# Order of TensorE's work in the odd slots of a software pipeline: projection ahead of turning the attention weights, values ahead of turning queries or keys

## What was changed

Only the order of TensorE's jobs in a slot changes. In even slots nothing changes place, since weights are turned and values taken in odd slots alone. In odd slots the order was: turn weights, project, turn queries or keys, out-projection and feed-forward jobs, values. It becomes: project, turn weights, values, turn queries or keys, out-projection and feed-forward jobs. What each job computes, the semaphores that it waits for and the orders of the other engines stay.

```diff
--- before.py
+++ after.py
@@ -392,12 +392,14 @@
                 for n in range(SLOTS):
                     if value_job(n) is not None:
                         value_rows(n, value_job(n))
+                    if n + 1 < BLOCKS:
+                        project(n + 1)
                     if group_job(n, PT_AT) is not None:
                         turn_weights(n, group_job(n, PT_AT))
-                    if n + 1 < BLOCKS:
-                        project(n + 1)
                     if group_job(n, SCORES_AT) is not None:
                         scores(group_job(n, SCORES_AT))
+                    if group_job(n, PT_AT) is not None:
+                        values(group_job(n, PT_AT))
                     if 0 <= n - TURN_AT < BLOCKS:
                         turn_queries_keys(n, n - TURN_AT)
                     k, q = divmod(n - OUT_AT, 4)
@@ -407,8 +409,6 @@
                         j, q = divmod(n - at, 8)
                         if q == 0 and 0 <= j < STEPS // 2:
                             what(j)
-                    if group_job(n, PT_AT) is not None:
-                        values(group_job(n, PT_AT))
 
             @block.scalar
             def _(act):
```

## What the kernel has to compute

```python
def attn_layer(x, Wqkv, qs, ksc, Wo):          # x: b, 1024, 128 tokens in this kernel, 16 heads of 64
    q, k, v = jnp.split(x @ Wqkv, 3, -1)
    q = l2norm(q) * qs
    k = l2norm(k) * ksc
    q = q * cos * scale + rotate_half(q) * sin * scale
    k = k * cos * inv + rotate_half(k) * sin * inv
    # windows of 32 queries see the window before and their own: 64 keys
    sim = jnp.einsum('bhwie,bhwje->bhwij', bq, bk2) * QK_SCALE
    attn = jax.nn.softmax(jnp.where(mask, -big, sim), -1)
    out = jnp.einsum('bhwij,bhwje->bhwie', attn, bv2)
    return out @ Wo

def ffn_layer(x, g, bln, W1, b1, W2, b2):
    xn = layernorm(x) * g + bln
    a, gate = jnp.split(xn @ W1 + b1, 2, -1)
    return a * jax.nn.gelu(gate) @ W2 + b2

for i in range(6):
    x = attn_layer(shift_tokens(x), ...) + x
    x = ffn_layer(shift_tokens(x), ...) + x
```

## Where the time went without the edit

| | |
|---|---|
| time, median of 3 runs | 3266.12 us (3264.56 to 3266.87) |
| profiled execution | 3276.38 us, span of its slowest core 3274.3 us |
| spans of the 8 cores | 3246.8 to 3274.3 us, mean granted clock 0.908 to 0.920 |
| busy: TensorE, VectorE, ScalarE, GpSimd | 2792.1, 2122.0, 1693.9, 1415.4 us |
| window 700 to 1000 us, inside a stack: TensorE, VectorE, ScalarE, GpSimd | 267.76, 225.11, 195.89, 209.23 us busy of 300, granted clock 1.00 |
| turning weights (L319), and queries or keys (L291), four matmuls each | 0.63 us, 0.63 to 0.66 us |
| values (L336), 64 matmuls | 1.14 us |
| copies out of TURN_PS by ScalarE (L451, L458, L464) | 0.59 us each |

### Its profile

How to read it: one execution, slowest core, us unless ns; L and a number is a source line. 1 busy time by engine, 2 the same in 40 slices (tenths; PEclk the granted TensorE clock), 3 DMA queues, 4 the chain that set the end, 5 groups by cost and what they waited for, 6 DMA issues and landing times. The chain is left out here.

```text
span 3274.3 us, 95297 instructions; the slowest of 8 cores (3246.8 to 3274.3 us)
## 1 busy us (share of the span) xinstructions
PE 2792.1 (85%) x39408; PEld 1876.9 (57%) x39408; DVE 2122.0 (65%) x3947; ACT 1693.9 (52%) x3013; POOL 1415.4 (43%) x1532
## 2 busy tenths in 40 slices
PE   6986899898989987899878888989898779858985
PEld 2444677666767764243356666766676534435773
DVE  5744776777777762977267777777777377254535
ACT  3354566666666652255556666666666434412221
POOL 1004766676776651000086767676766200022310
PEclk9897988999999996699879999999999889977876
DMA  1003222222222221000032223222322120010000
GB/s 49 2 2 97 61 67 75 66 76 79 75 73 74 61 61 44 1 2 1 32 92 62 73 69 84 77 82 64 90 54 61 42 65 1 5 63 7 2 2 7
DMA packets 88725, 163.48 MB, mean 50 GB/s; under 512 B 21092, under 2 KB 23599, under 8 KB 86888
## 3 DMA queue, kind: packets, MB, share of 16 engines
q1 hardware_dynamic: 88296, 157.40, 16.9%
HBM read 55.84 MB, written 0.52 MB: 17 GB/s over the span
## 5 line engine op out<-in xcount | busy, mean ns | idle before, releaser
L694 POOL TENSOR_TENSOR f_t<-f_t 128x512 f32<-128x512 f32 x384 | 489.6, 1275 | 396.3 <-DVE f_t L560 395.5
L1338 ACT ACTIVATE h_e<-banks 128x1024 f32<-128x1024 f32 (+1 forms) x288 | 281.7, 978 | 319.3 <-PE banks L1240 231.6
L708 POOL TENSOR_TENSOR f_qn<-f_t,f_rn 128x512 f32<-128x512 f32 x384 | 400.6, 1044 | 16.0
L1355 DVE TENSOR_REDUCE h_nm<-banks 128x1 f32<-128x512 f32 (+3 forms) x640 | 359.1, 603 | 69.6 <-PE banks L1278 42.3
L291 PE MATMUL banks<-c_ident,f_qn 128*128 128x128 f32 x1536 | 252.9, 289 | 103.1 <-ACT f_pt L464 92.4
L578 DVE TENSOR_REDUCE f_nm<-banks 128x8 f32<-128x512 f32 x192 | 132.4, 690 | 321.4 <-PE banks L309 321.2
L451 ACT COPY f_vt<-banks 128x512 f32<-128x512 f32 x192 | 112.9, 588 | 414.3 <-PE banks L284 413.8
L557 DVE TENSOR_TENSOR f_t<-banks,f_lt 128x512 f32<-128x512 f32 x384 | 259.9, 677 | 33.6 <-ACT f_sq L434 17.5
L291 PEld LDWEIGHTS banks<-c_ident,f_qn 128*128 128x128 f32 x1536 | 166.0, 143 | 200.9 <-issue 121.7
L1278 PE MATMUL banks<-h_ks,h_qs 128*128 128x512 bf16 (+3 forms) x640 | 244.8, 402 | 29.2 <-DVE h_nm L1355 15.4
L560 DVE TENSOR_TENSOR f_t<-banks,f_lt 128x512 f32<-128x512 f32 x384 | 261.3, 681 | 0.0
(11 more groups left out here) (256 smaller groups left out, 6034.6 us busy)
## 6 DMA issues: line engine op xcount, KB each, us to landing
f_v<-f_vt SPq DMA_DIRECT2D x576, 128.0 KB, 2.4
f_v<-f_vt SPq DMA_DIRECT2D x384, 64.0 KB, 2.0
f_wraw<-in_f_wa SPq DMA_DIRECT2D x60, 256.0 KB, 3.0
f_w<-in_f_w SPq DMA_DIRECT2D x12, 533.0 KB, 4.2
f_wo<-in_f_wo SPq DMA_DIRECT2D x12, 512.0 KB, 7.2
h_stack<-in_h_stack SPq DMA_DIRECT2D x3, 1536.0 KB, 8.5
f_k<-in_f_wa SPq DMA_DIRECT2D x2, 1536.0 KB, 7.8
h_tab<-in_h_tab SPq DMA_DIRECT2D x2, 1024.0 KB, 6.6
```

Source lines behind the costliest of these rows:

```text
L694: nc.gpsimd.tensor_tensor(T3[:, n % 3, :], T1[:, n % 2, :], T2[:, n % 2, :], ALU.add).then_inc(S["t3_done"], 1)
L708: nc.gpsimd.tensor_tensor(QN[:, m % 2, :].rearrange("p (h d) -> p h d", d=DH), T3[:, m % 3, :].rearrange("p (h d) -> p h d", d=DH), RN[:, ...
L1338: nc.scalar.activation(E[:, n % EBUF, :, :, c0:FT], ps[:, :, :, c0:FT], ACT.Exp, scale=scale).then_inc(S["exp_done"], 1)
L1355: nc.vector.tensor_reduce(out=NM[:, cq % 2, k, qt, h:h + 1], in_=ps[:, 0:w], axis=AX, op=ALU.max, negate=True).then_inc(S["job_done"], 1)
```

## Timing with the edit

New time over old: 1.0421, so slower.

| | before | after |
|---|---|---|
| median | 3265.61 us | 3403.8 us |
| ratio of the times | 1 | 1.0421 (95%: 1.04 to 1.0441) |
| span of the slowest core | 3274.3 us | 3403.2 us |
| spans of the 8 cores | 3246.8 to 3274.3 us | 3379.5 to 3403.2 us |
| mean granted clock of the 8 cores | 0.908 to 0.920 | 0.896 to 0.899 |

The changed kernel is 4.2% slower. Each of the eight cores is longer, by 126 to 142 us. The median of before is now over one more run. A ratio compares only the fast runs of two kernels, those in which the cores of neither die ran at a lower clock than the others, while the medians are over all runs, so in a few places the two differ.

The account below looks back on a forecast made before the run. The prediction took TensorE to set the pace in the two six-layer stacks. Nothing gained from the projection, +13 us, +5 us and about -12 us summed to +6 us, so 3272 us, range 3248 to 3290.

Parts of the forecast that it names:

- Step 1: Odd slots: projection moved ahead covers the first wait (89.6 us in all), but the second (103.1 us) grows: nothing gained.
- Step 2: Where gated matmuls fill the even slot, turning slips 0.8 us and its copy 0.27 us in 48 periods: +13 us.
- Step 3: After the release, values and turning change places; the next value rows wait some 0.1 us once a period: +5 us.
- Step 4: Odd slots: short waits ahead of variance, gates and down are now covered by the values, giving back about 12 us.

## Looking back

### Why the prediction was wrong

The prediction was 3272 us, 3248 to 3290; the kernel took 3403.8 us, a ratio of 1.0421.

**The main cause.** The changed order puts the values, 1.1 us of TensorE, ahead of the turning of queries or keys and of the feed-forward matmuls of the odd slots. In two of eight slots these start long chains on engines that work in order, and TensorE waits for their ends.

- Behind down, VectorE has about 6 us of jobs ahead of the score maxima. The down matmuls now come 1.1 us later against the next scores. The maxima, which were 0.56 us late behind the scores in the mean, are 1.67 us late, and TensorE waits 1.60 us in one piece ahead of the next values. Behind most such waits its clock then falls to half. This is most of the loss: slots 4 to 7 of the period of eight took 2.12 us more, about 102 us of the kernel.
- In the slot with the gates, the turning of the keys starts ScalarE's chain: its copy, a table load, three gelus, another table load, then the copy of the value rows. The next turning needs the bank that this last copy empties, 5.8 us after the first turning in both kernels. The values had filled part of that time; now they come ahead of it, and TensorE waits 1.22 us there, 55.3 us in all where it was 0.7 us. As TensorE was faster elsewhere in slots 0 to 3, the net is 0.57 us a period, about 27 us.

With the values put back to the end of the gates slot alone the ratio was 1.0265, and with them put back in the gates and the down slot 1.0039 (1.0 to 1.0078): these two slots of eight hold nearly the whole loss.

**Step 1, the projection hides the first wait but the second grows, nothing gained: right.** The projection moved alone gave a ratio of 0.9991 (0.9963 to 1.0018). The wait ahead of turning the weights went, and the wait behind it grew from 92.4 us to 188.6 us, against 181.3 us for both before. The row that told this ahead of time was the copy of the turned weights starting behind the exponential and not behind the turning.

**Step 2, the pair behind the gated matmuls slips by 0.27 us, +13 us: right in kind, too large.** With the projection moved alone that pair, slots 2 and 3, took 11.46 us where it was 11.38 us, 0.08 us in 48 periods, 4 us.

**Step 3, values and turning change places, which costs the value rows 0.1 us once a period, +5 us: right for the value rows, but this step failed in what it left out.** Waits of the value rows behind the copy of turned queries or keys went from 5.4 to 12.3 us. But the prediction followed the later turning only to the next value rows. Its copy also stands ahead of ScalarE's loads and gelus, and through them the turning of the next slot waits, 55.3 us. The traces before held the answer: the table load started 0.02 us behind that copy, the copy of the value rows right behind the second load at 946.72 us, and the turning that needs its bank at 947.45 us without a wait, 0.14 us behind the end of that copy. There was next to no slack, so 1.1 us of work taken out between the two turnings had to come back as a wait. That it is the turning, and not the gates, that holds up the chain in the changed kernel shows in the gelus, which started 0.64 us behind the end of the gates. With the turning put back ahead of the values, and the gates left behind them, the wait was 28.7 us, and it was then the gates for which the gelus waited.

**Step 4, the values now cover the waits ahead of variance, gates and down, -12 us: this step failed.** The waits ahead of the variance and the out-projection did shrink, from 7.4 to 1.9 us and from 4.9 to 2.9 us; those of gates and down, 4.2 and 2.7 us, did not change. But covering a job's wait with 1.1 us of other work also makes that job end later against all that comes behind it. The prediction asked only what these jobs wait for, and not who waits for them. Behind down that is VectorE's queue, and it was already the limit before: its maxima started 0.75 us behind the scores in the period traced.

**What the prediction did not have at all is the clock.** From 700 to 1000 us it was granted at 1.00 before and 0.95 after, and in the two stacks it was at the lower level for 34 us before and 205 us after. Of the waits ahead of values or turnings in the stacks of the changed kernel, none of 100 between 0.6 and 1.0 us had the clock fall within 2 us behind it, 3 of 78 between 1.0 and 1.5 us, and 44 of 60 of 1.5 us and more; before there were only 2 of the longest kind. No bound follows from these counts: with the values put back behind gates alone it was 10 of 38 between 1.0 and 1.5 us. That the low clock costs time was shown by adding work: 0.78 us of repeated projection inside each 1.65 us wait in the variance slots cut the wait to 0.96 us, the time at the lower level to 77 us and the time of the kernel from 3403.8 to 3368.57 us, a ratio of 1.0293 (1.0229 to 1.0358). So at least about 35 us of the 138 us by the medians, 42 us by the ratios, are the clock; this is net of what the added work itself cost.

**How the loss adds up, and what is open.** Slots 0 to 3 took 0.57 us more and slots 4 to 7 took 2.12 us more, 2.7 us a period, and 48 times that is about 130 us, against 128.9 us between the spans. In slots 4 to 7 TensorE's waits grew by 0.81 us; the other 1.31 us, about 63 us of the kernel, is work that took longer. That this is the clock is an estimate from these numbers: 171 us more at half speed can cost up to half of that, 85 us. Putting the values back behind gates took off 1.6 points of the ratio, putting them back behind down as well another 2.3, but the intervals of these runs are one to two points wide, and a kernel with the values put back behind down alone was not run, so the split between the two is rough. Whether anything more than chance made the projection and the values together slower (1.0421) than the values alone (1.0314, 1.0243 to 1.0384) was not settled.

### What to carry to other kernels

Before a job is moved ahead of others in an in-order queue, follow the jobs that it delays forward, to the engines that they feed and to what stands behind them there, and look for a consumer that starts without a wait right behind a long one: that is where the delay comes back. Hiding one of two waits in a row gains nothing where the second is set by another engine's queue; look at what the releasing instruction itself stood behind. And a wait of TensorE that grows can cost more than what it grew by, so look at the granted clock behind the longest waits before summing up idle time.

### What the runs showed of the hardware that was not expected

The clock of TensorE fell from 1.00 to 0.50 behind waits as short as 1.65 us in an otherwise dense stretch (255.41 us busy of 300), but not behind each: in the changed kernel it fell within 2 us behind 44 of 60 waits of 1.5 us and more. In the trace of one it stayed low from 743.3 to about 750 us. There 64 value matmuls took 1.93 us instead of 1.14 us, and a turning of four 1.11 us instead of 0.66 us. Adding matmuls to such a wait made the kernel faster, by 35 us for 48 times 0.78 us of added work.
